# A graph network kernel: 20 of GpSimd's row fetches move ahead of the records' fetch

**Profile.** How to read it: one execution, slowest core, us unless ns; L and a number is a source line. 1 busy time by engine, 2 the same in 40 slices (tenths; PEclk the granted TensorE clock), 3 DMA queues, 4 the chain that set the end, 5 groups by cost and what they waited for, 6 DMA issues and landing times.

```text
span 2136.8 us, 11621 instructions
## 1 busy us (share of the span) xinstructions
PE 758.4 (35%) x2731; PEld 401.5 (19%) x2731; DVE 1270.6 (59%) x1771; ACT 386.3 (18%) x537; POOL 1295.7 (61%) x1262
## 2 busy tenths in 40 slices
PE   8817999910100450000006777740001990000000
PEld 2203555500100210000003333420001760000000
DVE  9926888779120319891996999999706801580000
ACT  0034565531000000210011111111100550010000
POOL 7855777777777778375027777300771077177776
PEclk9958999965555675555557999975555995555555
DMA  3094333341000020101011111101001100100000
GB/s 109 22 365 174 111 112 121 112 180 61 2 15 1 12 69 24 55 13 70 0 63 43 34 34 39 28 9 61 13 13 63 52 21 13 64 11 13 12 13 11
DMA packets 63256, 119.56 MB, mean 56 GB/s; under 512 B 26541, under 2 KB 46382, under 8 KB 60790
## 3 DMA queue, kind: packets, MB, share of 16 engines
q1 hardware_dynamic: 12118, 59.49, 7.1%
q10 hardware_dynamic: 11040, 41.06, 5.3%
q0 software_dynamic: 40064, 18.67, 5.2%
HBM read 61.47 MB, written 57.66 MB: 56 GB/s over the span
## 4 chain that ended last, share of the span: by engine, by line
POOL 54%; issue 18%; DVE 13%; PE 8%; DMA 5%; ACT 1%; SPq 0%; DVEq 0%; POOLq 0%; ACTq 0%; PEldq 0%
POOL bufG L659 9%; POOL out L746 9%; POOL bufG L737 9%; POOL bufG L667 6%; POOL landing L672 6%; POOL xd L648 6%; PE ps L761 4%; POOL cand_feeders L667 3%; DMA xs<-in_x 2%; POOL messages L672 1%; DVE bufB L1482 1%; PE ps L991 1%; POOL short_slots L672 1%; POOL bufB L667 1%; POOL e_t L667 1%
## 5 line engine op out<-in xcount | busy, mean ns | idle before, releaser
L667 POOL DMA_INDIRECT bufG<-edge_table,x_src_i x138 | 133.0, 963 | 298.6 <-DMA edge_table<-xd 155.9
L737 POOL DMA_INDIRECT bufG<-edge_table,src_slot_i x196 | 195.2, 996 | 167.3 <-DMA edge_table<-xd 106.3
L648 POOL DMA_INDIRECT xd<-in_x,dst_i x196 | 247.1, 1261 | 62.2 <-issue 59.4
L746 POOL DMA_INDIRECT out<-xd,node_i x196 | 196.3, 1001 | 103.5 <-issue 62.1
L659 POOL DMA_INDIRECT bufG<-node_records,src_i x196 | 199.4, 1017 | 96.0 <-issue 62.4
L672 POOL DMA_INDIRECT landing<-bufG,x_own_i x138 | 134.0, 971 | 42.1 <-issue 42.1
L927 PE MATMUL ps<-w2c_sb,bufN 128*128 128x384 f32 x392 | 142.6, 502 | 13.6 <-DVEq L2195 9.8
L1580 DVE TENSOR_TENSOR xs<-xs,bufG 128x1344 f32<-128x1344 f32 (+1 forms) x15 | 22.0, 1464 | 191.9 <-DMA bufG<-landing 190.6
L842 PE MATMUL ps<-bufB,link_f 128*128 128x32 f32 x10 | 3.2, 411 | 338.4 <-DVEq L1652 259.5
L2196 DVE TENSOR_REDUCE ring_rows<-bufB 128x64 f32<-128x1024 f32 x98 | 117.1, 1206 | 0.0
L1132 ACT ACTIVATE bufA<-xd 128x1344 f32<-128x1344 f32 (+1 forms) x15 | 18.7, 1248 | 468.7 <-DVE xd L1519 419.2
(11 more groups left out here) (461 smaller groups left out, 2246.0 us busy)
## 6 DMA issues: line engine op xcount, KB each, us to landing
bufB<-in_x ACTq DMA_DIRECT2D x27, 512.0 KB, 3.8
out<-bufB ACTq DMA_DIRECT2D x25, 512.0 KB, 2.7
edge_table<-xd SPq DMA_DIRECT2D x12, 672.0 KB, 3.0
bufG<-landing SPq DMA_DIRECT2D x12, 672.0 KB, 5.8
node_records<-bufA SPq DMA_DIRECT2D x4, 1700.0 KB, 9.4
node_records<-bufG SPq DMA_DIRECT2D x4, 1700.0 KB, 10.0
bufN<-in_wt_cols ACTq DMA_DIRECT2D x30, 224.0 KB, 3.5
bufG<-in_x SPq DMA_DIRECT2D x4, 1600.0 KB
```

The costliest lines, as they stand in the source:

```text
L648: pool.indirect_dma_start(xd[:, c, :], None, x[0:NR, :], bass.IndirectOffsetOnAxis(ap=dst_i[:, c:c + 1], axis=0)).then_inc(xd_landed if c ...
L667: pool.indirect_dma_start(dest(c), None, table, bass.IndirectOffsetOnAxis(ap=idx[:, c:c + 1], axis=0)).then_inc(landed, 16)
L737: pool.indirect_dma_start(bufG[:, c * D:(c + 1) * D], None, tables[2], bass.IndirectOffsetOnAxis(ap=src_slot_i[:, c:c + 1], axis=0)).then_inc(
L746: pool.indirect_dma_start(out, bass.IndirectOffsetOnAxis(ap=node_i[:, j:j + 1], axis=0), xd[:, j, :], None).then_inc(scattered, 16)
```

**Timings so far.**

| what | before |
| --- | --- |
| profiled execution | 2138.57 us, span 2136.8 us |
| GpSimd busy | 1295.7 us (61%) |
| VectorE busy | 1270.6 us (59%) |
| TensorE matmul busy | 758.4 us (35%) |
| first own rows (90 columns) | 4.77 to 145.87 us |
| records' fetch (196 columns) | 179.49 to 441.26 us |
| own rows behind it (24 columns) | 441.56 to 476.85 us |
| feeders' store issued by SyncE | 455.8 us |
| longest single own row there | 6.34 us, at 444.07 |
| candidates' fetch (64 columns) | from 477.15 us, last issue 555.86 us |
| chain that ended last, share by engine | GpSimd 54%, issue 18%, VectorE 13%, TensorE 8%, DMA 5% |

**Reference program.**

```python
def _L0_gnn_ref(feat, src, dst):        # ten propagation steps
    deg = segment_sum(ones, dst, N)
    norm = where(deg > 0, deg ** -0.5, 0.0)[:, None]
    def step(h, _):
        h = segment_sum((h * norm)[src], dst, N) * norm
        return 0.9 * h + 0.1 * feat, None
    return scan(step, feat, None, length=10)[0]
...
x = _layernorm(x + _L0_gnn_ref(x, src, dst))
x = _layernorm(x + _L1_gnn_ref(x, attn_w, src, dst))              # attention over edges
x = _layernorm(x + _L2_gnn_ref(x, edge_weight, edge_attr_3, ...)) # edge convolution
x = _layernorm(x + _L3_gnn_ref(x, edge_index, W1, b1, W2, b2))    # two graph convolutions
```

**Patch.** One constant changes. The first place of the four keeps 4 columns of own rows instead of 24, so the count ahead of the records' fetch, T - sum(IDLE), goes from 90 to 110. The number of instructions and what each one moves stay as they are.

```diff
-IDLE = (24, 4, 46, 32)
+IDLE = (4, 4, 46, 32)
```

**After the run.** The kernel needs nearly the same time, 0.46% less.

The changed kernel takes 2128.61 us (median of six runs, 2126.74 to 2130.11) against 2138.51 us before (six runs beside it): 9.9 us less, ratio 0.9954 with a 95% interval of 0.9942 to 0.9965. The profiled execution has a span of 2126.3 us, against 2136.8.

The account below looks back on a forecast made before the run. One chain, GpSimd's successive fetches and VectorE's answering indices, was taken to set the end. Starting the candidates' fetch at 468.1 instead of 477.15 wins 9.0 us, some 10 with a sooner landing: 2129.0 us, range 2124.0 to 2133.5.

Parts of the forecast that it names:

- the 20 rows fit into the idle time in front: GpSimd before the records' fetch: 20 own rows at 0.95 + 0.30 us take 25 us of the 33.62 us idle.
- only 9.0 of the 25 us is won: Candidates' fetch: the feeders' store, landing at 468.1, becomes the last wait instead of own rows, so 477.15 - 468.1 = 9.0 us.
- The size of that term: Feeders' store ahead of the candidates' fetch: 9.0 us won, some 10 us if it lands a microsecond sooner.
- the records' fetch may start 1 to 3 us later at no cost: GpSimd's records' fetch: estimated 1 to 3 us later, free because VectorE reads the records only at 449.38, behind a fill.
- The room of 5 us: Between the records' fetch's last issue at 440.32 and VectorE's read at 449.38: about 5 us of delay costs nothing.
- only what the dense rounds lose counts: DMA engines, 93% busy from 146 to 180: of the moved rows' cost there, only delay to the dense rounds matters.
- the chain passes the gain on without slack: VectorE waited 21.90 us for the candidates' feeders, so it passes the gain on; no slack to the first state.
- The way to slower: Full DMA stretch: 20 rows delay record copies and dense rounds by 15 us, giving 2144 us; over 0.2% slower had chance 0.04.

**Why the prediction was right.**

The main cause of the 9.9 us (2138.51 to 2128.61): GpSimd issued 24 columns of own rows, which VectorE needs only much later, between the records' fetch and the candidates' fetch, at 1.25 us each, while what the candidates' fetch needs was ready 9 us before they ended. Twenty of them now lie in a wait for the record stores, which fell from 33.62 to 10.68 us, and the candidates' fetch starts at 467.96 instead of 477.15. With five columns moved the time was 2131.88 us, with ten 2129.84 us, with twenty 2128.61 us. Most is won with the first 7 or 8 columns, by an estimate (9 us at 1.25 us each; no kernel with 7 or 8 was run): behind them stands a second wait, for the store of the feeders, and the columns beyond bring only what that store gains when fewer rows run beside it.

Step by step:

1. **That the 20 rows fit into the idle time in front.** They ran from 144.00 to 169.90, 25.9 us where 25 were forecast, and 10.68 us of wait were left.
2. **That only 9.0 of the 25 us is won, since the feeders' store ends last next.** The new wait of 15.69 us ahead of the candidates' fetch is on exactly that store, 98 KB that VectorE makes from the records and the candidates' fetch reads. Two runs hold it up. With a 3.1 MB store of zeros issued later, out of the feeders' way, their store took 5.7 instead of 11.0 us, and the changed kernel fell to 2125.55 us. With the same edit on the kernel before the time stayed (2138.45 against 2138.25 us), since the rows ended last there.
3. **The size of that term.** Forecast was a landing at 468.1, or a microsecond sooner, and a fetch that starts with it: 9.0 to some 10 us won. The store was issued 0.4 us later (456.2), took 11.0 instead of 12.3 us with fewer rows beside it, and landed at 467.2. Then 0.70 us passed before the first fetch, a term that the sum had left out. Together the start is 467.96, 9.19 us earlier than before: small misses that cancel.
4. **That the records' fetch may start 1 to 3 us later at no cost.** It started 1.09 us later (180.58 against 179.49) and its last issue was 0.61 us later. In the kernel with twenty rows and the late store of zeros, whose front is the same, it started at 181.43, 1.94 us later. With five rows in front it came 0.39 us later, with ten 0.03 us earlier, so the delay does not grow row by row. The cause is not shown: GpSimd's queue took 0.7% of the 16 DMA engines from 146 to 180 us before and 3.8% after, which makes 3.1% of 34 us, 1.05 us of all engines, but with ten rows it took 2.5% and no delay came of it. That a later fetch costs nothing is borne out as far as it went. The fetch holds no share of the chain of waits from 175 to 445 us any more, and in the kernel before with the late store its last issue came 1.14 us later than in the kernel before (441.46 against 440.32) while VectorE read the records 0.16 us earlier. The room of 5 us was not tried beyond that.
5. **That only what the dense rounds lose counts.** A VectorE row of the dense rounds at 187.51 came at 188.12, and VectorE read the records at 449.99 instead of 449.38: 0.61 us, carried unchanged over 260 us. That read stands at 449.38 and 449.22 in the two kernels with no rows moved, at 449.82 with five, 449.72 with ten, and at 449.99 and 451.12 in the two with twenty. It is later wherever rows were moved, but two executions with the same work up to there lie 1.13 us apart, so how much of it is the rows' doing stays open.
6. **That the chain passes the gain on without slack.** The rows of VectorE after the candidates' fetch came 9.20 us earlier (559.03 to 549.83), and 9.27 us earlier at the last wait for own rows, before and after:

```profile
859.86 1.56 DVE L1968 SCALAR_TENSOR_TENSOR xd<-xd,bufG 128x1344 f32<-128x1344 f32 x1 [7.18 <-DMA xd<-in_x,dst_i]
...
850.59 1.56 DVE L1968 SCALAR_TENSOR_TENSOR xd<-xd,bufG 128x1344 f32<-128x1344 f32 x1 [7.28 <-DMA xd<-in_x,dst_i]
```

The span of the profiled execution fell by 10.5 us, more than the 9.2 us that this mechanism brings. Most of the rest appears between 1100 and 1480 us, in the edge convolution, which the change does not touch: a GpSimd fetch ahead of it starts 9.39 us earlier (1096.61 against 1106.00) and one behind it 10.18 us (1482.53 against 1492.71). Across the same stretch the lead over the kernel before shrank with five rows moved (7.05 to 6.46 us), stayed with ten (8.32 to 8.29), and shrank with twenty and the late store (12.60 to 11.61). None of these edits touches that stretch, so single executions move by up to a microsecond either way there. With five rows moved the lead also grew before it, from 5.84 us at the candidates' feeders to 6.90 us at the last wait for own rows. What makes such shifts was not tried. So the forecast of some 10 us came this close to the measured 9.9 us in part by luck: what it worked out is the 9.2 us.

The way to slower, that the full DMA stretch holds record copies and dense rounds back by 15 us, did not come about. The two executions with twenty rows in front show 1.09 and 1.94 us for the record copies and 0.61 and 1.74 us for the dense rounds.

The Trainium skill, "DMA: Bandwidth & Descriptors", section "Queues, rings and completion order", says that a DMA engine goes round the queues that have work, packet by packet. The trace agrees: from 460 to 466 us of the changed kernel the queue with the zeros and the queue with the feeders started 96 packets each, of 25 KB and of 0.8 KB, and a packet of zeros took 0.94 us. With that go the times of the store: 11.0 us for 98 KB beside two stores of 3.1 MB, and 5.7 us where one of the two is issued later. The same page's "Specifications" put the fabric ceiling at 435 GB/s; the window from 146 to 180 us shows 400 GB/s, below it, at a share of 0.97.

**What to carry to other kernels.**

Independent work that an engine does behind a batch on the critical chain should stand in front of that batch, if the engine waits there anyway. What it is worth is the distance to the next wait that ends there, not the time of the moved work: look up when each of the semaphores of that wait is set, and take the latest. If the next limit is a small store among large ones, issue a large store behind it, but only once the small one ends last: issuing one 3.1 MB store of zeros later brought 3.1 us with the change and nothing without.

**What the runs showed of the hardware.**

- One indirect fetch of GpSimd is held until VectorE's fill of 128 x 6272 floats is over. In the changed kernel the fill ran from 444.79 to 450.08, and the fetch from 444.67 to 451.02, 6.35 us instead of 0.94. In all six traces it is the third own row behind the records' fetch, and it ends 0.93 to 0.94 us after the fill. It takes 6.28 to 6.35 us in five of them, and 5.03 us in the kernel before with the late store, where it starts 1.19 us into the fill. There the fetch in front of it started 0.06 us ahead of the fill and took 0.94 us, while in the kernel with ten rows moved a fetch that started 0.06 us ahead was held. So what picks the fetch that is held stays open. The Trainium skill, "SBUF — State Buffer", section "Who interferes with whom", says that a VectorE instruction with at most one SBUF input does not contend with GpSimd outside the 2-port modes, and this fill has no input at all; no run here shows which mode it ran in. What decides is the measured row: the held fetch did not get on beside this fill.
- A 98 KB store costs 12.3, 11.0 or 5.7 us according to what else is under way: two large stores with own rows beside, the same without the rows, and one large store. Beside the large stores its packets of 0.8 KB take turns with packets of 25 KB, which take 0.94 us each without own rows and 1.00 us with them.
- Twenty indirect fetches of 128 rows of 128 bytes, put into a stretch in which the DMA engines were already 93% busy, took as long as elsewhere on GpSimd (0.94 to 0.95 us for nearly all; single ones 1.87 and 1.24 us). The record copies were there 1.09 and 1.94 us later in the two executions with them; ten such fetches came with no delay (0.03 us earlier).
